# Two output blocks of a 1024x1024 layer accumulated side by side instead of one after the other

## What was changed

Output blocks 0 and 1 of both layers are now made by a function of their own, `hidden_first`, in which the loop over input blocks is the outer one: each input block k, high and low part, is used for block 0 and then for block 1, four matmuls in a row, before the next k. The two accumulations are open together in the two halves of bank `fb[0]`; the start flag is set on the first matmul of the bank alone, the stop flag on the last. The waits for the input pairs stand in the same places of the k loop. The other three calls per layer are as before, less the waits.

```diff
-                def hidden(name, b, ih, il, done, in_hi, in_lo):
+                def hidden_first(name, ih, il, done, in_hi, in_lo):
+                    for m in range(2):
+                        loaded(exact, me, name, m)
+                    for k in range(FB):
+                        if k % 2 == 0:
+                            pe.wait_ge(in_hi.sem, in_hi.at(me, k // 2 + 1))
+                            pe.wait_ge(in_lo.sem, in_lo.at(me, k // 2 + 1))
+                        for m in range(2):
+                            wb = ffn_weight(exact, name, k, m)
+                            mm = wide(fb[0][:, m * N:(m + 1) * N], [(wb, a) for a in parts(exact, ih[:, k, :], il[:, k, :])],
+                                      start=(k == 0 and m == 0), stop=(k == FB - 1 and m == 1))
+                            if k == FB - 1:
+                                mm.then_inc(done.sem, 1)
+
+                def hidden(name, b, ih, il, done):
                     for m in (2 * b, 2 * b + 1):
                         loaded(exact, me, name, m)
                         for k in range(FB):
-                            if m == 0 and k % 2 == 0:
-                                pe.wait_ge(in_hi.sem, in_hi.at(me, k // 2 + 1))
-                                pe.wait_ge(in_lo.sem, in_lo.at(me, k // 2 + 1))
                             wb = ffn_weight(exact, name, k, m)
...
                 for b in range(4):
                     pe.wait_ge(l1_d.sem, l1_d.at(me, b + 5))
-                    hidden("h1", b, hid0h, hid0l, h1_mm, hid0_hi, hid0_lo)
+                    if b == 0:
+                        hidden_first("h1", hid0h, hid0l, h1_mm, hid0_hi, hid0_lo)
+                    else:
+                        hidden("h1", b, hid0h, hid0l, h1_mm)
...
                 for b in range(4):
                     pe.wait_ge(gelu1_d.sem, gelu1_d.at(me, 2 * b + 2))
-                    hidden("h2", b, hid1h, hid1l, h2_mm, hid1_hi, hid1_lo)
+                    if b == 0:
+                        hidden_first("h2", hid1h, hid1l, h2_mm, hid1_hi, hid1_lo)
+                    else:
+                        hidden("h2", b, hid1h, hid1l, h2_mm)
```

## What the kernel has to compute

```python
def _tlin(x, w, s):
    return jnp.einsum('bsi,oi->bso', x, w) * s
h = silu(_tlin(x, w1_w, w1_s)) * _tlin(x, w2_w, w2_s)     # 256 -> 1024
h = gelu(_tlin(h, h1_w, h1_s), approximate=False)         # 1024 -> 1024
h = gelu(_tlin(h, h2_w, h2_s), approximate=False)         # 1024 -> 1024
return _tlin(h, w3_w, w3_s)                               # 1024 -> 256
```

## Baseline

| | before |
|---|---|
| median of 3 | 2035.2 us (2034.15 to 2038.66) |
| profiled execution, its own time | 2034.73 us |
| span of the profile | 2032.9 us |
| granted TensorE clock, mean | 0.999 |
| TensorE busy | 1999.6 us (98%), 17508 matmuls |
| VectorE busy | 1576.4 us (78%) |
| ScalarE busy | 1260.2 us (62%) |
| GpSimd busy | 68.4 us (3%) |

### One profiled run, no edit

How to read it: one execution, slowest core, us unless ns; L and a number is a source line. 1 busy time by engine, 2 the same in 40 slices (tenths; PEclk the granted TensorE clock), 3 DMA queues, 4 the chain that set the end, 5 groups by cost and what they waited for, 6 DMA issues and landing times.

```text
span 2032.9 us, 46801 instructions
## 1 busy us (share of the span) xinstructions
PE 1999.6 (98%) x17508; PEld 1972.9 (97%) x17508; DVE 1576.4 (78%) x4242; ACT 1260.2 (62%) x2495; POOL 68.4 (3%) x104
## 2 busy tenths in 40 slices
PE   7999999999999999999999999999999999999998
PEld 7999999999999999999999999999999999999998
DVE  7787778877778877787877788777788777878777
ACT  5665656665656666566656566665566665666564
POOL 0000000000000000000000000000000000000000
PEclk9999999999999999999999999999999999999999
DMA  8000000000000000000000000000000000000000
GB/s 295 7 12 12 12 7 6 12 12 11 12 1 11 12 12 12 11 1 12 11 12 12 7 6 12 12 11 12 1 11 12 12 12 12 1 12 11 12 7 7
DMA packets 23360, 34.22 MB, mean 17 GB/s; under 512 B 2945, under 2 KB 19713, under 8 KB 23186
## 3 DMA queue, kind: packets, MB, share of 16 engines
q1 hardware_dynamic: 23186, 31.46, 4.6%
HBM read 23.07 MB, written 8.39 MB: 15 GB/s over the span
## 4 chain that ended last, share of the span: by engine, by line
PE 61%; DVE 15%; ACT 12%; issue 11%; SPq 1%; DVEq 0%; DMA 0%; ACTq 0%; POOLq 0%; POOL 0%
PE fb L363 39%; PE ab L363 19%; ACT raw L784 4%; ACT L777 2%; DVE raw L934 2%; ACT hid0h L702 1%; DVE work L1039 1%; DVE work L1038 1%; DVE att L1010 1%; ACT hid1h L702 1%; DVE v L993 1%; DVE hid1l L837 1%; DVE small L985 1%; DVE small L983 1%; DVE small L1008 1%
## 5 line engine op out<-in xcount | busy, mean ns | idle before, releaser
L363 PE MATMUL fb<-hid1h,wwhole 128*128 128x256 f32 x2048 | 486.2, 282 | 17.0 <-DVE hid1l L837 16.2
L363 PE MATMUL fb<-hid1l,wwhole 128*128 128x256 f32 x2048 | 477.0, 278 | 0.0
L363 PE MATMUL fb<-hid0l,wwhole 128*128 128x256 f32 x2048 | 471.5, 278 | 0.0
L363 PE MATMUL fb<-hid0h,wwhole 128*128 128x256 f32 x2048 | 471.4, 278 | 0.0
L363 PEld LDWEIGHTS fb<-hid1h,wwhole 128*128 128x128 f32 x2048 | 385.4, 188 | 26.3 <-ACT hid1h L702 19.8
L363 PEld LDWEIGHTS fb<-hid1l,wwhole 128*128 128x128 f32 x2048 | 385.6, 188 | 0.0
L363 PEld LDWEIGHTS fb<-hid0l,wwhole 128*128 128x128 f32 x2048 | 385.3, 188 | 0.0
L363 PEld LDWEIGHTS fb<-hid0h,wwhole 128*128 128x128 f32 x2048 | 385.3, 188 | 0.0
L784 ACT ACTIVATE raw<-fb,sh_s 128x256 f32<-128x256 f32 x512 | 213.1, 467 | 197.8 <-PE fb L363 196.8
L363 PE MATMUL fb<-xnth,wwhole 128*128 128x256 f32 x1024 | 237.5, 276 | 0.0
L363 PE MATMUL fb<-xntl,wwhole 128*128 128x256 f32 x1024 | 237.3, 276 | 0.0
(11 more groups left out here) (210 smaller groups left out, 4638.1 us busy)
## 6 DMA issues: line engine op xcount, KB each, us to landing
xin<-x SPq DMA_DIRECT2D x32, 256.0 KB, 2.7
out<-xin SPq DMA_DIRECT2D x32, 256.0 KB, 2.2
stage_more<-stage_w SPq DMA_DIRECT2D x6, 512.0 KB, 7.2
sgate<-stage_w SPq DMA_DIRECT2D x4, 512.0 KB, 4.8
shift<-stage_w SPq DMA_DIRECT2D x4, 512.0 KB, 5.6
v<-stage_w SPq DMA_DIRECT2D x4, 512.0 KB, 5.8
raw<-stage_w SPq DMA_DIRECT2D x3, 512.0 KB, 6.0
mixed<-stage_w SPq DMA_DIRECT2D x3, 512.0 KB, 8.4
```

What stands on the lines that cost most here:

```text
L363: mm = pe.matmul(o, a, b, start=start and i == 0, stop=stop and i == len(pairs) - 1)
```

## Measured

The edit saved 1.8% of the run time.

The kernel with the change took 2000.15 us (median of 4, 1997.12 to 2000.65) against 2034.97 us (median of 4, the profiled execution now among them), 34.8 us less. The ratio of the two is 0.9824 with a 95% interval of [0.9813, 0.9836], so it is faster by 1.76%.

The account below looks back on a forecast made before the run. TensorE was taken to bound the kernel, busy 1999.6 of 2032.9 us; removing the second layer's stalls was worth 27 us, so 2035.2 - 27 = 2008 us, range 2001 to 2021.

Parts of the forecast that it names:

- The main cause: Second 1024x1024 layer's start: 24 matmuls before the fourth input pair, not 12; TensorE arrives some 0.4 us after it is ready.
- the stall term: Fourth-pair waits at the second layer's start: about 1.0 us lost per half, 25 to 32 us in all, 27 us taken.
- missing records: The wait is listed in 25 places of 32; if the others are only unrecorded, the gain is 32 us.
- undisturbed, a matmul starts every 0.115 us: TensorE's pace in the second layer without waits, 0.69 us over six matmuls, used to time its arrival at the fourth pair.
- The opposite case: Outputs alternating every two matmuls run 0.005 us slower per matmul: 10 us, leaving 2018 us; over 0.013 us, slower, chance 0.03.
- No gain from the change in the first layer: The first layer shows no wait like the second layer's fourth-pair wait and gains nothing.

## Looking back

### Why the prediction was wrong, and where it was right

The prediction was 2008 us with a range of 2001 to 2021; the kernel took 2000.15 us, 0.85 us below the range. The direction and the mechanism of the stall held; one term of the sum, the pace of TensorE outside the stall, was put at nothing without a reason. Term by term: the stall gave 28.3 us and not 27, the pace 8.4 us and not 0, and 1.7 us were lost in the set-up. The parts of this that experiments tie to the change, 28.3 and 4.0 us, would with the set-up's 1.7 us leave 2004.4 us (an estimate from these sums), inside the range; it is the rest of the pace that took the time below it.

- **The main cause held.** The kernel is faster because TensorE comes to the fourth pair of inputs of the second 1024x1024 layer after 24 matmuls and not after 12, when VectorE has already made it. The stalls at this place summed to 33.6 us over 32 halves before and 5.3 us after, where the 5.3 us are steps that every kernel has and no wait is left. With the matmuls in the new order but the waits left ahead of the same matmul numbers as before, the kernel took 2033.83 us (ratio 0.9998 [0.9988, 1.0008]): the order alone gains nothing without the later waits. The fourth pair was ready 0.5 us before TensorE came to it; the prediction had some 0.4.
- **The size of the stall term was about right.** The prediction took 1.0 us per half from one start of the layer and 27 us over the kernel; the sums of all starts give 28.3 us. The list of waits had 25 entries, and the prediction asked whether the other seven were missing records; they were short stalls. Every half stalled, 23 by about 1.1 us and 9 by about 0.4 us.
- **The step that failed: "undisturbed, a matmul starts every 0.115 us".** The prediction took one pace for all matmuls and left everything but the stall as it was. There are two paces, 113.3 and 118 ns, and TensorE keeps one of them until a wait or work of another kind comes. The slow pace cost 21.8 us before and 13.4 us after; these 8.4 us were in no term. They have two parts, less 0.5 us that the other stages had more.
- **4.0 us of them go with the stall, and that is shown.** They were lost in the second layer behind a fast first layer, 4.2 us before and 0.2 after. There the second layer was slow in 10 of 22 halves before, in 10 of 26 with the new order and the old waits, and in none of 64 halves of the three kernels without the stall. A stall of 0.1 to 0.2 us ahead of the third input pair brings the slow pace back. With the order of the change and that pair waited for early, it came in 11 of 19 halves and cost 4.1 us more than with the change, where the stalls cost 3.8 us more. With six inputs for block 0, six for block 1 and then the last two for each, it came in 18 of 27 halves and cost 7.0 us more, the stalls 5.0 us.
- **4.9 us of them go with the pace of the first layer, and no run shows that the change brought them:** 3.9 us in the first layer and 1.0 us in the second behind a slow first one. The first layer was slow in 10 of 32 halves before and in 3 after. It was slow in 15 with the change made in the second layer alone, in 14 with the two blocks alternating pair by pair, and in 13, 6 and 5 in the others, with and without the new order. With the change in the second layer alone, four executions gave 2000.3 to 2008.8 us, and the slowest is the one with 15 slow first layers. While the stall stood, a slow first layer cost little, because it shortened the stall from about 1.1 to 0.4 us; without the stall it costs its 0.57 us in full. With the first layer slow as often as before, the kernel would have taken 2004 us or more (2000.15 + 3.9, an estimate), inside the range. So the prediction missed by what may be luck of the first layer's pace, which it did not have as a term.
- **The opposite case didn't come.** The prediction feared that outputs that alternate every two matmuls run slower, 10 us over the kernel. In the second layer's two blocks that alternate, 23 steps took 2.62 us, 0.114 us each, which is the fast pace. The 0.12 us of the last layer is the slow of the two paces, and it appears in layers that don't alternate too.
- **No gain from the change in the first layer is shown; the prediction had none.** With the change in the second layer alone the kernel took 2002.39 us, ratio 0.9837 [0.9821, 0.9854], against 0.9824 [0.9813, 0.9836] with the whole change; the intervals overlap.
- **1.7 us of the difference of the two profiles go the other way** and lie ahead of the first instruction that the change touches: 4 us of the set-up ran at a granted clock of 0.59 on average instead of 1.00.

The Trainium skill, "Perfetto Trace Analysis", Optimization Strategy, advises to look for the gaps of the busiest engine, find the semaphore behind each, and let the dependency start sooner or finish faster. The trace agrees that the gap was where the gain lay; here neither producer changed, and the consumer was made to need the data later.

What selects the pace is open. The runs show when it is taken up (at the release of a wait, and at the start of the projection just ahead of the first layer) and that the granted clock was 1.00 at both paces. Both paces occur with each order of the blocks and in both output halves. A stall isn't the only way in: without one, the second layer was slow in all 17 halves that had a slow first layer and opened a sequence, and in none of the 15 that had a slow first layer and closed one.

### What to carry to other kernels

When one engine is busy for 98% and stalls only where a layer begins, because the last inputs arrive late, run two outputs side by side over the inputs: each input is needed at twice the distance, for no extra work. It cost nothing here because ScalarE waited for both outputs anyway. Check the place of the wait by the arrival time of each input against the number of matmuls ahead of it, and look at more than one repetition. A stall's price is its idle time and what the engine does after it: compare the count of instructions in equal stretches behind the stall in several repetitions before summing.

### What the runs showed of the hardware

- A stream of 256-column matmuls with a weight load each ran at one of two steady paces, 113.3 or 118 ns per matmul (73 or 70 in 8 us, 118 or 113 in 13 us), at the same granted clock of 1.00 and with no idle time between them.
- The release of a wait of 0.1 to 0.2 us was enough to change the pace of some 88 matmuls behind it (86 to 89 of the 96 up to the next work of another kind), in 29 of 46 halves with a fast first layer.
- The idle time that the profile lists understates the stall: 16.2 us in 25 waits were listed, 28.2 us in 32 halves were lost by the starts. A matmul's 0.28 us covers the first part of each gap (a step of 0.96 us is listed as 0.68 us idle), and seven shorter stalls, steps of 0.39 to 0.40 us, are not listed at all.
